# Two state-space scans: x dt from the bank by VectorE, low parts by GpSimd, and exponents' products over all 128 rows

## What was changed

VectorE multiplies the transposed x by dt straight out of the bank into xq, which gets five buffers in place of two; the ScalarE copy of it is gone. GpSimd makes xw from xq (so the decay is no longer multiplied by dt ahead) and subtracts the low parts of the weights for every group but the first. The matrix L holds, for each head, all 128 rows with zeros in all but 16 of them (eight by 128 columns in place of two), and each exponents' product takes all 128 rows in place of 32. ScalarE copies the columns for the cumulative sums (dA4) a round ahead of the operations that read the sums.

```diff
--- before.py
+++ after.py
...
@@ -2349,14 +2349,14 @@
                 q.out = [w[:, 2048:3072].rearrange("p (c n) -> p c n", c=4)]
             q.hi2 = pick(2, 1024)
             q.nx = 3 if ng > 1 else 2
-            q.xc, q.sz, q.xt = some(q.nx, 4, 512), some(q.nx, 4, 512), some(5, 512)
+            q.xc, q.sz, q.xq = some(q.nx, 4, 512), some(q.nx, 4, 512), some(5, 512)
             q.yacc = pick(NT, 256) if ng > 1 else H
             q.BT, q.CT = some(2, 2, 512)
             q.acc = q.BT.rearrange("p a (b n) -> p (a b) n", n=128)
             q.Btok, q.STm = some(2, 2, 4, 128)
             q.E, q.R = some(2, 8, 128), some(2, 4, 128)
-            q.R2, q.L = some(2, 4, 128), some(2, 2, 128)
-            q.st, q.xq, q.xw, q.sq = (some(2, 512) for _ in range(4))
+            q.R2, q.L = some(2, 4, 128), some(2, 8, 128)
+            q.st, q.xw, q.sq = (some(2, 512) for _ in range(3))
             q.y = some(3, 512)
             q.EC, q.sel = some(2, 512), pick(4, 128)
             q.dtr, q.dt, q.dA, q.cum, q.wd, q.cd = some(6, NT, nh)
@@ -2375,7 +2375,7 @@
         SSD["ssd3"] = ssd_buffers("ssd3", 4096, 64)
         s_xz, s_wo = [sig(f"xz_in{i}") for i in range(8)], [sig(f"wo_in{i}") for i in range(2)]
 
-        ROUND = (("add", 3), ("wo", 3), ("E", 0), ("gate", 2), ("state", 1), ("x", 0), ("scan", -5), ("keep", 0), ("S", 1), ("xt0", -2), ("decay", 0), ("merge", 1), ("conv", -7), ("silu", -3), ("split", -8), ("scale", -1), ("sum", 2), ("square", 2), ("y", 1), ("z", -7), ("mask", 0), ("xd", 0), ("xt", -3))
+        ROUND = (("add", 3), ("wo", 3), ("E", 0), ("gate", 2), ("state", 1), ("x", 0), ("scan", -5), ("keep", 0), ("S", 1), ("xt0", -2), ("decay", 0), ("merge", 1), ("conv", -7), ("silu", -3), ("split", -8), ("scale", -1), ("sum", 2), ("square", 2), ("y", 1), ("z", -7), ("mask", 0), ("xd", 0), ("xt", -3), ("scan0", -6))
         LEAD = {-9: [("dt",), ("softplus",), ("bc", 0, 0), ("dA",)], -8: [("bc", 1, 0), ("bc", 0, 1)],
                 -7: [("cum",)], -5: [("ready",)], -4: [("bc", 1, 1)], 0: [("bc", 0, 2), ("bc", 1, 2)]}
 
@@ -2397,7 +2397,7 @@
                     n = r - lag
                     if not 0 <= n < N or step == "split" and (n < 8 or n // 4 % 2):
                         continue
-                    if step in ("silu", "xd", "scan", "scale") and n % 4:
+                    if step in ("silu", "xd", "scan0", "scan", "scale") and n % 4:
                         continue
                     if step in ("xt", "xt0"):
                         if (step == "xt0") != (n % 4 == 0):
@@ -2503,9 +2503,7 @@
                 for u in range(2):
                     b = ps.take(pe, "E", si, n, u)
                     pe.wait_ge(G, "R", si, j)
-                    at = 64 * u + 32 * (c4 // 2)
-                    rows = slice(at, at + 32)
-                    pe.mm(b, rnd(q.L[j % 2][rows, c4 % 2, :]), rnd(q.R[j % 2][rows, :, :].rearrange("p h n -> p (h n)")),
+                    pe.mm(b, rnd(q.L[j % 2][:, 4 * u + c4, :]), rnd(q.R[j % 2].rearrange("p h n -> p (h n)")),
                           True, True).then_inc(PE, "E", si, n, u)
                 if c4 > 0:
                     b = ps.take(pe, "EC", si, n)
@@ -2514,7 +2512,7 @@
             elif step in ("conv", "z"):
                 b = ps.take(pe, step, si, j, c4)
                 i = c4 if step == "conv" else 4 + c4
-                pe.wait_ge(V, "split", si, g, c4)
+                pe.wait_ge(G if g else V, "split", si, g, c4)
                 for t in range(4 * b_, 4 * b_ + 4):
                     pe.wait_ge(V, "hl", si, t)
                 for c in range(2):
@@ -2545,10 +2543,10 @@
             elif step == "y":
                 b = ps.take(pe, "y", si, n)
                 pe.wait_ge(V, "W", si, n)
-                pe.wait_ge(G, "xq", si, n)
+                pe.wait_ge(V, "xq", si, n)
                 for h in range(8):
                     strip = slice(64 * (h % 2), 64 * (h % 2) + 64)
-                    pe.mm(b[strip, cols(h // 2)], q.xq[n % 2][:, h * 64:(h + 1) * 64], q.E[n % 2][:, h, :], True, True)
+                    pe.mm(b[strip, cols(h // 2)], q.xq[n % 5][:, h * 64:(h + 1) * 64], q.E[n % 2][:, h, :], True, True)
                 pe.then_inc(PE, "y", si, n)
             elif step == "wo":
                 b = ps.take(pe, "wo", si, n)
@@ -2609,12 +2607,6 @@
                 a.act(q.xc[j % q.nx], q.xc[j % q.nx], ACT.Silu).then_inc(A, "xc", si, j)
                 a.wait_ge(A, "z", si, j, 3)
                 a.act(q.sz[j % q.nx], q.sz[j % q.nx], ACT.Silu).then_inc(A, "sz", si, j)
-            elif step == "xt":
-                b = ps.of("xt", si, n)
-                if n >= 5:
-                    a.wait_ge(G, "xw", si, n - 5)
-                a.wait_ge(PE, "xt", si, n)
-                a.act(q.xt[n % 5], b.ap, ACT.Copy).then_inc(A, "xt", si, n).frees(b)
             elif step == "xd":
                 a.wait_ge(PE, "xt", si, n + 3)
                 for i in range(4):
@@ -2626,7 +2618,7 @@
                     a.wait_ge(s_wo[g % 2], "in", g)
                 for i in range(4):
                     a.act(wo[:, i, :], wo[:, i, :], ACT.Copy, scale=nw[:, g * 4 + i:g * 4 + i + 1]).then_inc(A, "wo", si, g)
-            elif step == "scan":
+            elif step == "scan0":
                 four = q.dA[:, 4 * b_:4 * b_ + 4, g * 8:g * 8 + 8]
                 a.wait_ge(V, "dA", si)
                 if j:
@@ -2634,6 +2626,7 @@
                 for u in range(2):
                     a.act(q.dA4[:, 64 * u:64 * u + 64].rearrange("p (i r h) -> p i r h", i=4, r=4),
                           bc(four[:, :, 4 * u:4 * u + 4].unsqueeze(2), [128, 4, 4, 4]), ACT.Copy).then_inc(A, "dA4", si, j)
+            elif step == "scan":
                 b, sc = ps.of("cumT", si, j), wts["scan_c"]
                 if j:
                     a.wait_ge(V, "L", si, j - 1)
@@ -2653,6 +2646,12 @@
                 a.act(q.rs[:, 1, t:t + 1], b.ap[:, 0:1], ACT.Sqrt, bias=epsc[:, 0:1], scale=1.0 / q.di)
                 a.then_inc(A, "rms", si, t).frees(b)
 
+        def low_xz(e, si, q, g, c4):
+            w, h = [x.rearrange("p c (u n) -> p c u n", u=2)[:, :, :, cols(c4)] for x in (q.xz, q.hi2)]
+            e.wait_ge(A, "split", si, g, c4)
+            for c in range(2):
+                e.tt(rnd(w[:, c, :, :]), w[:, c, :, :], f32(h[:, c, :, :]), ALU.subtract).then_inc(e.done, "split", si, g, c4)
+
         def v_unit(v, si, q, j, c4, step):
             (g, b_), n, t = q.jobs[j], 4 * j + c4, 4 * q.jobs[j][1] + c4
             y = q.y[n % 3]
@@ -2661,11 +2660,16 @@
                 v.wait_ge(A, "E", si, n)
                 v.wait_ge(V, "BC", si, b_)
                 v.tt(E, E, bc(q.STm[:, b_, c4, :].unsqueeze(1), [128, 8, 128]), ALU.mult).then_inc(V, "W", si, n)
-            elif step == "split":
-                w, h = [x.rearrange("p c (u n) -> p c u n", u=2)[:, :, :, cols(c4)] for x in (q.xz, q.hi2)]
-                v.wait_ge(A, "split", si, g, c4)
-                for c in range(2):
-                    v.tt(rnd(w[:, c, :, :]), w[:, c, :, :], f32(h[:, c, :, :]), ALU.subtract).then_inc(V, "split", si, g, c4)
+            elif step == "split" and g == 0:
+                low_xz(v, si, q, g, c4)
+            elif step == "xt":
+                b = ps.of("xt", si, n)
+                if n >= 5:
+                    v.wait_ge(PE, "y", si, n - 5)
+                    v.wait_ge(G, "xw", si, n - 5)
+                v.wait_ge(PE, "xt", si, n)
+                v.tt(v8(q.xq[n % 5]), v8(b.ap), bc(q.dt[:, t, g * 8:g * 8 + 8].unsqueeze(2), [128, 8, 64]), ALU.mult)
+                v.then_inc(V, "xq", si, n).frees(b)
             elif step == "conv":
                 v_conv(v, si, q, ("conv", si, j, c4), g * 4 + c4, q.xc[j % q.nx][:, c4, :])
             elif step == "scan":
@@ -2729,17 +2733,15 @@
         def g_unit(g_, si, q, j, c4, step):
             (g, b_), n, t = q.jobs[j], 4 * j + c4, 4 * q.jobs[j][1] + c4
             heads = slice(g * 8, g * 8 + 8)
-            if step == "x":
-                x = v8(q.xt[n % 5])
-                g_.wait_ge(A, "xt", si, n)
-                if n >= 2:
-                    g_.wait_ge(PE, "y", si, n - 2)
-                g_.tt(v8(q.xq[n % 2]), x, bc(q.dt[:, t, heads].unsqueeze(2), [128, 8, 64]), ALU.mult).then_inc(G, "xq", si, n)
+            if step == "split" and g:
+                low_xz(g_, si, q, g, c4)
+            elif step == "x":
                 if c4 < 3:
                     m = state_of(j, c4)
+                    g_.wait_ge(V, "xq", si, n)
                     if m >= 2:
                         g_.wait_ge(PE, "S", si, unit_of(m - 2))
-                    g_.tt(v8(q.xw[m % 2]), x, bc(q.wd[:, t, heads].unsqueeze(2), [128, 8, 64]), ALU.mult)
+                    g_.tt(v8(q.xw[m % 2]), v8(q.xq[n % 5]), bc(q.wd[:, t, heads].unsqueeze(2), [128, 8, 64]), ALU.mult)
                     g_.then_inc(G)
                 g_.mark("xw", si, n)
             elif step == "scan":
@@ -2747,9 +2749,9 @@
```

(25 more changed lines are left out.)

## What the kernel has to compute

```python
hbc = silu(conv(...))                      # depthwise causal convolution over time, K = 4
dt = softplus(dt + dt_bias); A = -exp(A_log)
cum = cumsum(dt * A)                       # inside a chunk
scores = einsum('bcihn,bcjhn->bcijh', C_c, B_c) * exp(cum_i - cum_j, i >= j) * dt_c
Y_diag = einsum('bcijh,bcjhp->bcihp', scores, x_c)
states = einsum('bclh,bclhn,bclhp->bchpn', exp(cum_end - cum) * dt_c, B_c, x_c)
# prev_states: a recurrence over the chunks
Y_off = einsum('bclhn,bchpn,bclh->bclhp', C_c, prev_states, exp(cum))
y = (Y_diag + Y_off + D * x) * silu(gate)
out = rms(y) * norm_w @ out_proj_w
```

## Baseline

| | before |
|---|---|
| median of 3 timed runs | 1966.46 us (1965.51 to 1967.33) |
| span of the profiled execution, first to last instruction | 1943.9 us |
| TensorE matmul busy | 1691.9 us (87%) |
| VectorE busy | 1457.5 us (75%) |
| ScalarE busy | 1222.1 us (63%) |
| GpSimd busy | 891.9 us (46%) |
| mean granted TensorE clock | 0.926 of full speed |

### Its profile

How to read it: one execution, slowest core, us unless ns; L and a number is a source line. 1 busy time by engine, 2 the same in 40 slices (tenths; PEclk the granted TensorE clock), 3 DMA queues, 4 the chain that set the end, 5 groups by cost and what they waited for, 6 DMA issues and landing times. The chain is left out here.

```text
span 1943.9 us, 29621 instructions
## 1 busy us (share of the span) xinstructions
PE 1691.9 (87%) x10866; PEld 1350.1 (69%) x10866; DVE 1457.5 (75%) x3045; ACT 1222.1 (63%) x2463; POOL 891.9 (46%) x870
## 2 busy tenths in 40 slices
PE   6899579979994667798878998899999999997899
PEld 4799257858992356696667886667777777775788
DVE  7888687577886766686677667678788888877576
ACT  4587247646871269317932544888988989887443
POOL 0775541107856300301722220267788787878321
PEclk9999789989996779798989998999999999999799
DMA  8797214117973100000020100000100000000111
GB/s 306 230 294 241 66 55 150 51 35 235 295 228 92 60 1 2 1 1 0 1 97 1 37 30 1 23 12 22 34 17 23 28 23 20 25 14 1 45 49 36
DMA packets 74605, 139.86 MB, mean 72 GB/s; under 512 B 11476, under 2 KB 52564, under 8 KB 73428
## 3 DMA queue, kind: packets, MB, share of 16 engines
q1 hardware_dynamic: 63700, 108.50, 16.9%
q0 software_dynamic: 10752, 29.37, 5.3%
HBM read 113.72 MB, written 24.12 MB: 71 GB/s over the span
## 5 line engine op out<-in xcount | busy, mean ns | idle before, releaser
L79 PE MATMUL ps<-H_r,wt_r 128*128 128x512 f32 (+1 forms) x732 | 284.6, 429 | 11.7 <-ACT wt L87 4.7
L79 PE MATMUL ps<-work_r 128*128 128x256 f32 (+2 forms) x1200 | 248.0, 297 | 6.7 <-DVE work_r L91 2.6
L87 ACT ACTIVATE work<-ps 128x512 f32<-128x512 f32 (+3 forms) x354 | 168.1, 498 | 120.4 <-PE ps L79 103.3
L91 DVE TENSOR_TENSOR work<-work,ps 128x512 f32<-128x512 f32 (+4 forms) x304 | 170.7, 562 | 90.9 <-ACT work L87 57.6
L79 PE MATMUL ps<-wt,work 128*128 128x256 f32 (+1 forms) x1120 | 221.0, 372 | 20.4 <-POOL work L91 10.0
L99 DVE SCALAR_TENSOR_TENSOR wt<-ps,wt 128x511 f32<-128x511 f32 (+2 forms) x234 | 174.3, 747 | 47.2 <-ACT wt L87 41.1
L79 PEld LDWEIGHTS ps<-work_r 128*128 128x128 f32 (+1 forms) x1200 | 189.8, 187 | 28.6 <-DVE work_r L91 11.4
L79 PEld LDWEIGHTS ps<-wt,work 128*128 128x128 f32 (+1 forms) x1120 | 168.4, 201 | 44.6 <-ACT work L87 10.0
L79 PEld LDWEIGHTS ps<-H_r,wt_r 128*128 128x128 f32 (+1 forms) x732 | 139.8, 191 | 63.0 <-issue 14.5
L91 POOL TENSOR_TENSOR work<-work 128x256 f32<-128x256 f32 (+2 forms) x160 | 131.8, 827 | 108.1 <-ACT work L87 87.6
L87 ACT ACT_TABLE_LOAD x113 | 145.0, 1283 | 47.7 <-DVE lmv L119 29.2
(11 more groups left out here) (255 smaller groups left out, 4203.0 us busy)
## 6 DMA issues: line engine op xcount, KB each, us to landing
ering<-in_moe_w SPq DMA_DIRECT2D x87, 624.0 KB, 5.8
ye<-work SPq DMA_DIRECT2D x64, 256.0 KB, 4.6
wt<-in_ssd_wg SPq DMA_DIRECT2D x64, 128.0 KB, 2.2
ye<-early SPq DMA_DIRECT2D x1, 4096.0 KB, 14.6
wt<-in_ssd_wg SPq DMA_DIRECT2D x8, 512.0 KB, 3.6
Hd<-H SPq DMA_DIRECT2D x16, 128.0 KB, 1.7
wt<-in_ret_fc SPq DMA_DIRECT2D x2, 1024.0 KB, 11.7
work<-Hd,work POOLq DMA_INDIRECT x128, 4.8
```

Source lines behind the costliest of these rows:

```text
L79: self.last = self.e.matmul(o, l, r, start=start, stop=stop, skip_group_check=True)
L87: self.last = self.e.activation(o, a, f, **kw)
L91: self.last = self.e.tensor_tensor(o, a, b, op)
```

## Forecast, written ahead of the run

TensorE was taken to set the pace, so only its stalls could be won: 16 x 0.6 + 8 x 1 = 18 us, plus up to 6, halved to 12 to 13 us; predicted 1954 us, range 1940 to 1968.

## Timing with the edit

About level: a run takes 0.25% less time than it did.

The changed kernel takes 1960.68 us (median of 20 runs, 1955.13 to 1964.28) beside 1966.09 us of the kernel before (20 runs, 1961.01 to 1970.12): ratio 0.9975, 95% interval 0.9967 to 0.9983. It is faster by 0.25%, 5.4 us, where 12 to 13 us had been forecast.

The account below looks back on a forecast made before the run.

Parts of the forecast that it names:

- About 1 us in every second job from VectorE no longer held by the split: Scan stages: VectorE loses the low parts and its wait for ScalarE; about 1 us gained in each of 8 jobs.
- about even: GpSimd's work per unit: loses one product with x (about 1.2 us), gains low parts and an L four times as long.
- 0.6 us per job from the copy ahead of the SiLUs: ScalarE: its bank copy (0.58 us) right ahead of the SiLUs goes, gaining 0.6 us in each of 16 jobs.
- even in work: VectorE: gains a bank operation (0.68 us per unit), loses low parts (25.2 us of 300) and 14.5 us of waiting.
- Up to 0.1 us per unit from full-row exponents' products: TensorE: two full products in sequence, weights loading early, gain 0 to 0.1 us per unit, up to 6 us in all.
- The small scan adds nothing that counts: Small scan stage: its contribution to the gain was taken as nothing that counts.
- The other side: Scan units: TensorE waits and lost overlap cost 64 x 0.4 less the 18, about 1974 us; slower given 0.14.
- GpSimd's late low parts: GpSimd: low parts come behind its wait for the squares; with the xt bank, TensorE waits some 0.2 us more per unit.
- the bank freed by VectorE: The xt bank is freed behind VectorE's mask; with GpSimd's low parts, TensorE waits some 0.2 us more per unit.
- The lost overlap of the two 32-row products: TensorE: full-row exponents' products no longer run side by side, costing 0.2 us per unit.
- Halving the sum: Whole forecast: TensorE's recorded idle time is only some 2% (about 9 us), so the sum is halved to 12 to 13 us.

## Looking back

### Why the prediction was right in direction and wrong in size

The main cause of the small gain: in the seven jobs of the large scan in whose rounds the weights of the next group of heads are split (the split jobs below), the low parts, now made by GpSimd, reach TensorE late, at two places. In a job's third unit they stand behind GpSimd's products for the exponents, one of which the same change made three times as long, and TensorE waits 1.29 us. In its first unit they stand right behind ScalarE's high parts, and GpSimd takes 1.88 us for a pair that took VectorE 0.76; TensorE waits 1.69 us there, 0.53 before. Those seven jobs lost 10.0 us; the rest of the scan's 64 units gained 12.1. With the low parts and high parts merely made one round earlier, both waits for low parts are gone (one of 1.24 us for a ScalarE copy behind the SiLUs stays in the first unit): the split jobs fell from 36.04 to 34.39 us and the 64 units from 530.28 to 520.35.

- **"About 1 us in every second job from VectorE no longer held by the split."** This step failed, in sign, and the sum counted eight such jobs where there are seven. They became 1.30 us longer (34.74 to 36.04). The wait for the high parts didn't vanish with its engine; it is GpSimd's now, 23.6 us of 300 where VectorE had waited 14.5. Ahead of the third pair of low parts stand 1.91 + 1.04 + 1.04 us of products for L and R, and TensorE waits 1.29 us. With the exponents' products back on 32 rows L takes 0.61 us, the wait is 0.23 us and these jobs take 34.75 us.
- **GpSimd "about even".** True of its sum (55.3 us in a pair of jobs before, 53.4 after) and no answer to the question: it had 27.20 and 28.09 us of work in the two jobs, and has 29.30 and 24.09. The work was put into the job that had no room.
- **0.6 us per job from the copy ahead of the SiLUs.** The row was misread. The operation of 0.58 us right ahead of the table load and the SiLUs, which was taken for ScalarE's copy of x, is an exponential, and the changed kernel has it in the same place with the same 0.58 us. That the size came near is partly luck: one copy of x did stand 2.5 us ahead of that exponential and another behind the SiLUs, and both went. With the low parts back on VectorE and the exponents' products back on 32 rows, so that ScalarE's relief is left (with the columns for the sums made a round earlier, for which the sum had no term, and one product less on GpSimd; no run parts the three), jobs without a split went from 34.45 to 33.65 us, 0.80. The split jobs lost 1.14 us in that kernel, since VectorE, with x dt to make as well, then works for 12 us on end and TensorE waits for it. The prediction called VectorE "even in work"; its low parts come all in four rounds of a job, on top of the x dt.
- **Up to 0.1 us per unit from full-row exponents' products.** 0.56 us per job of four units with the low parts on VectorE (33.65 to 33.09) and 0.32 with them on GpSimd (33.41 to 33.09): 0.08 to 0.14 per unit, around the upper end. But its price in the split jobs by way of GpSimd, 1.29 us net (34.75 to 36.04), was not in the sum.
- **"The small scan adds nothing that counts."** It went from 44.37 to 42.26 us between its first and last y, 2.1 of the 5.4 us, a part of which may be the clock's (0.92 granted there before, 0.96 after).
- **The other side.** The prediction named GpSimd's late low parts and the bank freed by VectorE as the way to a slower kernel, at some 0.2 us per unit together. The first came, in the split jobs alone, and not behind GpSimd's wait for the squares but behind the products and the high parts named above; the bank became a wait of TensorE that counts only where VectorE made the low parts too (9.2 us over the large scan with full-row products, 0.2 in the changed kernel). The lost overlap of the two 32-row products did not come: the full ones are faster in sequence.
- **Halving the sum** for TensorE's small idle time was not the step that failed; in jobs without a split 1.36 us of 34.45 were to be had, about 4%, twice what the busy share shows.

### What to carry to other kernels

Before work moves to an engine that is "even" on average, put it into the rounds in which it will run: behind which in-order operations it stands there, and how soon the consumer asks for it. Two parts of one change can meet in one engine's order: with the low parts on VectorE the split jobs took 35.78 us with the longer L and the full-row products and 35.88 without; with the low parts on GpSimd, behind L, they took 36.04 and 34.75. Where a period of two jobs shows in the work, measure the two jobs apart; their mean hid a gain of 1.4 us and a loss of 1.3.

### What the runs showed of the hardware

Two products on 32 rows that run side by side cost TensorE more than two on all 128 rows in sequence. The weight loads of before, around the exponents' products of one unit (start, us):

```profile
1506.12 0.18 PEld L79 LDWEIGHTS ps<-ering_r,work_r 32*128 32x128 f32 x2 [0.33 <-issue]
1506.54 0.19 PEld L79 LDWEIGHTS ps<-work_r 128*128 128x128 f32 x1 [0.24 <-issue]
```

and of after:

```profile
1421.72 0.40 PEld L79 LDWEIGHTS ps<-ering_r,work_r 128*128 128x128 f32 x2
1422.17 0.19 PEld L79 LDWEIGHTS ps<-work_r 128*128 128x128 f32 x1
```

The load pauses of 0.33 and 0.24 us are gone, and from the start of the output projection to the first product behind the exponents it is 2.42 us (1420.21 to 1422.63) in place of 2.58 (1504.30 to 1506.88). With the 32-row products put back into the changed kernel it is 2.59 (1419.74 to 1422.33). The Trainium skill, "TensorEngine Tiling (Array Packing)", Key Properties, says that changing the tiling mode drains TensorE; the two pauses agree with it.

GpSimd and VectorE slow each other. VectorE's mask takes 1.22 us with GpSimd idle and 2.10 where it starts beside GpSimd's product for R (1441.03, 1.04 us) and a pair of low parts follows that, in the timeline of after:

```profile
1421.65 1.22 DVE L91 TENSOR_TENSOR ering<-ering 128x1024 f32<-128x1024 f32 x1
...
1441.05 2.10 DVE L91 TENSOR_TENSOR ering<-ering 128x1024 f32<-128x1024 f32 x1
```

That pair takes 2.40 us, where pairs at other places of these two jobs take 1.42 to 1.88. With the 32-row products put back, mask and pair start together, and the mask keeps its 1.22 us while the pair takes 2.50:

```profile
1440.13 2.50 POOL L91 TENSOR_TENSOR wt_r<-wt,wt_r 128x256 fp32r<-128x256 f32 x2
1440.13 1.22 DVE L91 TENSOR_TENSOR ering<-ering 128x1024 f32<-128x1024 f32 x1
```

The Trainium skill, "SBUF — State Buffer", Who interferes with whom, says that a VectorE instruction with two inputs in SBUF contends with a GpSimd instruction that reads SBUF, and that one of them then waits for the other; the mask has two such inputs, and the trace agrees. In the third unit the slow pair alone doesn't make the stall: these 2.50 us, behind the short L, left TensorE a wait of 0.23 us, where it was 1.29 behind the long one. In the first unit the slow pair and its place behind the high parts were not taken apart; the earlier split shows only that, with time in hand, neither makes TensorE wait.
